# Token stage of an early-fusion block: LayerNorm scale and means folded into the projection weights, per-token scales applied to the product, last transposes taken by column halves

## The chip, the cores and the metric

One Trainium2 chip, one of its cores. The metric is device time of one execution in microseconds (us), lower is better; the time of the kernel before is a median of 3 runs. All data is float32 unless a row says otherwise.

## The reference, cut to what matters

The whole program is a small model: a token stage, an attention block, a mixture-of-experts block, a second attention block and a quantised feed-forward block. The change touches the token stage only, which turns 32 images into 36 patch tokens each, beside one class token and 32 text tokens:

```python
patches = x.reshape(b, C, h, P, w, P)                  # b=32, C=3, h=w=6, P=16
patches = patches.transpose(0, 2, 4, 3, 5, 1).reshape(b, h * w, P * P * C)   # 768 values a patch
z = _layernorm(patches, ln1_g, ln1_b)                  # over the 768
z = jnp.einsum('bnp,pe->bne', z, W_proj) + b_proj      # 768 -> 256
z = _layernorm(z, ln2_g, ln2_b)                        # over the 256
z = jnp.concatenate([cls, z], axis=1) + pos_emb
# _layernorm(x, g, b): (x - mean) * rsqrt(var + 1e-5) * g + b
```

(The feature order of the patches in the kernel is channel, row, pixel; the weight rows are loaded to match.)

## The kernel before

Everything runs in blocks that all engines leave together. The first block makes constants, the second is `tokens`, the third `attention`. Inside a block each engine has its own program, written out by hand, and the engines meet only at semaphores; every engine runs its own list strictly in order. So the end of `tokens` is the end of its slowest chain, and `attention` starts after it.

The image rows lie with (patch row, sample) on partitions: `img_hi` holds patch rows 0 to 3 (128 partitions), `img_lo` rows 4 and 5 (64 partitions). A column of patches w (of 6) is a stripe of 16 pixels in each of 48 rows. The stage does this:

1. SyncE (SP) issues the six image loads, then the text, then weights for `attention`. ScalarE (ACT) issues the projection weights `tok_w` and eight small loads (L136 to L145).
2. VectorE (DVE) takes mean and variance of each patch (L206, L210) for hi, then lo; GpSimd (POOL) makes (var + eps)^-0.5 (L180, L182).
3. DVE writes normalised patches `xn` = (x - mean) * rstd, twelve instructions (L220).
4. For each pair of patch columns w = 0, 1, 2 (384 tokens): TensorE (PE) turns the 768 features in six steps c of four transposes (L272: two of 128x128 and two of 64x64), into two PSUM banks in turn; ACT (L154) and DVE (L228) take turns to copy them to `tok_xt` with gain and shift of the first LayerNorm. Then PE multiplies: two halves e of the 256 outputs, six matmuls each, 384 columns wide (L281). ACT copies each product to `tok_zt`, outputs on partitions, adding the projection's bias (L162).
5. After all three, for eight groups q of four samples: PE turns `tok_zt` back, eight transposes (L291), so that the 36 tokens lie on partitions; DVE takes statistics (L235, L240); POOL makes the scale (L192, L194); DVE makes -mean*rstd (L254); ACT normalises (L170); DVE multiplies by the gain (L246); POOL adds shift and position and writes the result `H` (L186). `tok_zn` has two buffers, so ACT of group q waits for POOL of group q-2.

The profile counts a float32 matmul of the source as two instructions and a transpose as one.

Of the kernel before, what the change touches and what calls it, by code (L numbers as in the profile page):

```python
# [12 lines left out]
F32 = mybir.dt.float32  # L13
# [9 lines left out]
NB = 32  # L23
# [34 lines left out]
def tokens(nc, k, ins):  # L58

    with ExitStack() as ctx:  # L60
        sb = lambda n, s, d=F32: ctx.enter_context(nc.sbuf_tensor(n, s, d))
        used = []
        sem = lambda n: used.append(ctx.enter_context(nc.semaphore(n))) or used[-1]

        img = [sb("img_hi", [128, ROWS, 96]), sb("img_lo", [64, ROWS, 96])]
        size = [128, 64]
        xn = [sb("xn_hi", [128, SIDE, ROWS * PIX]), sb("xn_lo", [64, SIDE, ROWS * PIX])]
        wt = sb("tok_w", [128, 2, 3, D])
        g1 = sb("tok_g1", [128, 2, 3])
        b1 = sb("tok_b1", [128, 2, 3])  # L70
        bp = sb("tok_bproj", [128, 2])
        g2 = sb("tok_g2", [NPT, D])
        pos = sb("tok_pos", [NPT, D])
        b2 = sb("tok_b2", [NPT, D])
        cls = sb("tok_cls", [1, D])
        pos0 = sb("tok_pos0", [1, D])
        st = [sb(f"tok_st{g}", [size[g], SIDE, 2, 6]) for g in range(2)]
        mv = [sb(f"tok_mv{g}", [size[g], SIDE, 2]) for g in range(2)]
        rs = [sb(f"tok_rs{g}", [size[g], SIDE]) for g in range(2)]
        xt = [sb(f"tok_xt{i}", [128, 6, 384]) for i in range(2)]  # L80
        zt = sb("tok_zt", [128, 2, NB, NPT])
        st2 = sb("tok_st2", [NPT, NB, 6])
        mv2 = sb("tok_mv2", [NPT, NB, 2])
        rs2 = sb("tok_rs2", [NPT, NB])
        zn = [sb(f"tok_zn{i}", [NPT, 4, D]) for i in range(2)]
        s_img = [sem("s_img_hi"), sem("s_img_lo")]
        s_w = sem("s_tok_w")
        s_col = sem("s_tok_columns")
        s_row = sem("s_tok_rows")
        s_txt = sem("s_txt")  # L90
        s_crow = sem("s_cls_row")
        s_cls = sem("s_cls_stored")
        s_st = sem("s_tok_stats")
        s_mv = sem("s_tok_meanvar")
        s_ve = sem("s_tok_vareps")
        s_rs = sem("s_tok_rstd")
        s_xn = sem("s_tok_xn")
        s_tp = sem("s_tok_transposed")
        s_te = [sem("s_tok_xt_by_act"), sem("s_tok_xt_by_dve")]
        s_z = sem("s_tok_z")  # L100
        s_ze = sem("s_tok_z_evacuated")
        s_zt = sem("s_tok_z_tokens")
        s_st2 = sem("s_tok_stats2")
        s_mv2 = sem("s_tok_meanvar2")
        s_ve2 = sem("s_tok_vareps2")
        s_rs2 = sem("s_tok_rstd2")
        nmr = sb("tok_nmr", [NPT, NB])
        s_nmr, s_zn, s_zg, s_pos = (sem(f"s_tok_{n}") for n in ("nmr", "zn", "zn_g", "tokens"))
        zero = sb("zero", [92, 6 * D])
        s_zero = sem("s_zero")  # L110
# [22 lines left out]
        @block.scalar  # L133
        def _(act):
            row = lambda n: ins[n].rearrange("(a d) -> a d", a=1)
            act.dma_start(wt[:], ins["L0_tok_W_proj"].rearrange("(h p c) e -> p h c e", h=2, c=3)).then_inc(s_w, 16)  # L136
            act.dma_start(g1[:], ins["L0_tok_ln1_g"].rearrange("(h p c) -> p h c", h=2, c=3)).then_inc(s_col, 16)
            act.dma_start(b1[:], ins["L0_tok_ln1_b"].rearrange("(h p c) -> p h c", h=2, c=3)).then_inc(s_col, 16)
            with nc.allow_non_contiguous_dma(reason="256 numbers, once"):
                act.dma_start(bp[:], ins["L0_tok_b_proj"].rearrange("(e p) -> p e", e=2)).then_inc(s_col, 16)  # L140
            act.dma_start(g2[:], row("L0_tok_ln2_g").broadcast_to([NPT, D])).then_inc(s_row, 16)
            act.dma_start(b2[:], row("L0_tok_ln2_b").broadcast_to([NPT, D])).then_inc(s_row, 16)
            act.dma_start(pos[:], ins["L0_tok_pos_emb"][0, 1:NPT + 1, :]).then_inc(s_row, 16)
            act.dma_start(pos0[:], ins["L0_tok_pos_emb"][0, 0:1, :]).then_inc(s_row, 16)
            act.dma_start(cls[:], ins["L0_tok_cls_token"][0, 0:1, :]).then_inc(s_row, 16)  # L145
            act.wait_ge(s_col, 48)
            for w in range(3):
                for c in range(0, 6, 2):
                    n = 6 * w + c
                    act.wait_ge(s_tp, n + 1)  # L150
                    if w >= 2:
                        act.wait_ge(s_z, 2 * (w - 1))

                    act.activation(xt[w % 2][:, c, :], bk[c % 2][:, 0:384], ACT.Identity,  # L154
                                   bias=b1[:, c % 2, c // 2:c // 2 + 1],
                                   scale=g1[:, c % 2, c // 2:c // 2 + 1]).then_inc(s_te[0], 1)
                for e in range(2):
                    act.wait_ge(s_z, 2 * w + e + 1)
                    src = bk[2 + e][:, 0:384].rearrange("p (w h b) -> p w h b", w=2, h=SIDE)
                    for v in range(2):  # L160
                        dst = zt[:, e].rearrange("p b (h w) -> p w h b", w=SIDE)[:, 2 * w + v]
                        i = act.activation(dst, src[:, v], ACT.Identity, bias=bp[:, e:e + 1])  # L162
                    i.then_inc(s_ze, 1)
            for q in range(NB // 4):
                act.wait_ge(s_nmr, q + 1)
                if q >= 2:
                    act.wait_ge(s_pos, q - 1)
                for j in range(4):
                    b = 4 * q + j
                    i = act.activation(zn[q % 2][:, j, :], bk[2 * (q % 4) + j // 2][0:NPT, D * (j % 2):D * (j % 2) + D],  # L170
                                       ACT.Identity, bias=nmr[:, b:b + 1], scale=rs2[:, b:b + 1])
                i.then_inc(s_zn, 1)

        @block.gpsimd
        def _(pool):
            attention_zeros(pool, k)
# [6 lines left out]

            def positions(q):
                pool.wait_ge(s_zg, q + 1)
                pool.tensor_tensor(k.H[0:NPT, 4 * q:4 * q + 4, :], zn[q % 2][:],  # L186
                                   pos[:].unsqueeze(1).broadcast_to([NPT, 4, D]), ALU.add).then_inc(s_pos, 1)

            for q in range(NB // 4):
                pool.wait_ge(s_mv2, q + 1)  # L190
                v = rs2[:, 4 * q:4 * q + 4]
                pool.tensor_scalar(v, mv2[:, 4 * q:4 * q + 4, 1], EPS, None, ALU.add).then_inc(s_ve2, 1)  # L192
                pool.wait_ge(s_ve2, q + 1)
                pool.tensor_tensor(v, v, k.mhalf[0:NPT, 0:4], ALU.pow).then_inc(s_rs2, 1)  # L194
                if q >= 2:
                    positions(q - 2)
            positions(NB // 4 - 2)
            positions(NB // 4 - 1)

        @block.vector  # L200
        def _(dve):
            for g in range(2):
                dve.wait_ge(s_img[g], 64 if g == 0 else 32)
# [8 lines left out]
            dve.wait_ge(s_row, 80)  # L212
            dve.tensor_tensor(cls[:], cls[:], pos0[:], ALU.add).then_inc(s_crow, 1)
            dve.tensor_tensor(pos[:], pos[:], b2[:], ALU.add).then_inc(s_crow, 1)
            dve.wait_ge(s_rs, 2)
            for w in range(SIDE):
                for g in range(2):
                    v = img[g][:, :, PIX * w:PIX * w + PIX]
                    o = xn[g][:, w, :].rearrange("p (r x) -> p r x", x=PIX)
                    i = dve.tensor_scalar(o, v, mv[g][:, w, 0:1], rs[g][:, w:w + 1], ALU.subtract, ALU.mult)  # L220
                i.then_inc(s_xn, 1)
            dve.wait_ge(s_col, 48)
            for w in range(3):
                for c in range(1, 6, 2):
                    dve.wait_ge(s_tp, 6 * w + c + 1)
                    if w >= 2:
                        dve.wait_ge(s_z, 2 * (w - 1))
                    dve.tensor_scalar(xt[w % 2][:, c, :], bk[c % 2][:, 0:384],  # L228
                                      g1[:, c % 2, c // 2:c // 2 + 1], b1[:, c % 2, c // 2:c // 2 + 1],
                                      ALU.mult, ALU.add).then_inc(s_te[1], 1)  # L230
            def stats(q):

                dve.wait_ge(s_zt, q + 1)
                for j in range(4):
                    i = dve.bn_stats(st2[:, 4 * q + j, :],  # L235
                                     bk[2 * (q % 4) + j // 2][0:NPT, D * (j % 2):D * (j % 2) + D])
                i.then_inc(s_st2, 1)
                dve.wait_ge(s_st2, q + 1)
                for j in range(4):
                    i = dve.bn_aggr(mv2[:, 4 * q + j, :], st2[:, 4 * q + j, :])  # L240
                i.then_inc(s_mv2, 1)
# [2078 lines left out]
```

## Time and profile before

| | |
|---|---|
| median of 3 runs | 1132.26 us (1130.33 to 1134.56) |
| profiled execution, its own time | 1131.56 us |
| its span in the profile | 1129.8 us |
| first statistics of the image start | 19.24 us |
| first transpose starts | 36.64 us |
| last instruction of the token stage starts, lasts | 130.65 us, 2.33 us |
| first instruction of `attention` starts | 135.11 us |

Times inside the profile are us from the start of the span. PE, PEld (weight loads of PE), DVE, ACT, POOL are engines; a name with q (ACTq) is the engine's queue of issued DMAs. "ps" is PSUM.

### The profile page before, as it was taken

The page shows a single profiled execution, that of the slowest core. Times are in us where ns is not written, and L with a number is a line of the kernel's source. Part 1 is how long each engine was busy: PE and PEld are TensorE (multiplying, and loading weights), DVE is VectorE, ACT ScalarE, POOL GpSimd, SP SyncE. Part 2 cuts the span into 40 slices and gives each one's busy share as a digit, 9 for nine tenths or more (in the row PEclk, how much of TensorE's full clock was granted, in tenths as well). Part 3 has the DMA queues.
Part 4 walks back from the last instruction along what each step waited for, and adds up shares of the span by engine and source line. Part 5 has one row for each costly group of instructions (what it writes and reads, how often), then busy time and mean ns, then how long its engine had stood idle before and what let it go on. Part 6 is the DMA issues. An engine that isn't in the chain of part 4 may idle for free. (4 is left out here: it accounts for less than half of the span.)

```text
span 1129.8 us, 22311 instructions
## 1 busy us (share of the span) xinstructions
PE 891.1 (79%) x7790; PEld 743.3 (66%) x7790; DVE 677.7 (60%) x1672; ACT 509.6 (45%) x1111; POOL 391.5 (35%) x379
## 2 busy tenths in 40 slices
PE   0695089999996452999963999999999999956766
PEld 0353067777775442788843998999989999953334
DVE  3417668888883750221113667777777777646867
ACT  0123346666662361111113555565655656437654
POOL 2006634545441583900005535354453524200000
PEclk9978589999996555999985899999999999986769
DMA  9400000000000713554400000000000000000002
GB/s 184 122 7 0 1 2 2 1 0 0 0 0 2 239 45 101 179 181 148 143 21 16 16 1 12 1 10 6 2 8 0 6 0 0 2 1 1 1 11 70
DMA packets 33077, 43.55 MB, mean 39 GB/s; under 512 B 8944, under 2 KB 27394, under 8 KB 33028
## 3 DMA queue, kind: packets, MB, share of 16 engines
q1 hardware_dynamic: 23536, 33.67, 10.1%
q0 software_dynamic: 8256, 8.34, 2.8%
q10 hardware_dynamic: 1236, 0.91, 0.4%
q8 instruction: 29, 0.48, 0.2%
q14 instruction: 20, 0.16, 0.0%
HBM read 34.21 MB, written 9.04 MB: 38 GB/s over the span
## 5 line engine op out<-in xcount | busy, mean ns | idle before, releaser
L1440 ACT ACTIVATE ta_o_hi<-ps 128x276 fp32r<-128x276 f32 x256 | 98.9, 403 | 146.7 <-PE ps L1366 146.7
L1383 PE MATMUL ps<-ta_o_hi,tied_w_hi 128*128 128x276 f32 x512 | 159.5, 311 | 0.0
L1587 DVE TENSOR_TENSOR ta_o_lo<-ps,ta_o_hi 128x276 fp32r<-128x276 f32 x256 | 105.3, 445 | 88.0 <-ACT ta_o_hi L1440 87.0
L1384 PE MATMUL ps<-ta_o_lo,tied_w_hi 128*128 128x276 f32 x512 | 148.6, 290 | 0.0
L1385 PE MATMUL ps<-ta_o_hi,tied_w_lo 128*128 128x276 f32 x512 | 148.5, 290 | 0.0
L1713 POOL TENSOR_TENSOR ta_e<-ta_e,ta_rc 69x552 f32<-69x552 f32 x64 | 70.9, 1108 | 163.4 <-DVE ta_rc L1573 163.2
L1383 PEld LDWEIGHTS ps<-ta_o_hi,tied_w_hi 128*128 128x128 f32 x512 | 97.2, 190 | 5.7 <-issue 3.9
L717 POOL TENSOR_TENSOR at_e<-at_e,at_rc 69x552 f32<-69x552 f32 x64 | 69.5, 1106 | 80.8 <-DVE at_rc L675 80.8
L1384 PEld LDWEIGHTS ps<-ta_o_lo,tied_w_hi 128*128 128x128 f32 x512 | 97.3, 190 | 0.0
L1385 PEld LDWEIGHTS ps<-ta_o_hi,tied_w_lo 128*128 128x128 f32 x512 | 96.8, 189 | 0.0
L1364 PE MATMUL ps<-ta_at_hi,ta_xhi 69*128 69x276 f32 x256 | 79.0, 308 | 5.5 <-DVE H L1593 3.8
L1365 PE MATMUL ps<-ta_at_lo,ta_xhi 69*128 69x276 f32 x256 | 75.6, 295 | 0.0
L1366 PE MATMUL ps<-ta_at_hi,ta_xlo 69*128 69x276 f32 x256 | 75.5, 295 | 0.0
L1170 DVE TENSOR_SCALAR ex_h<-ps 128x276 f32<-128x276 f32 x32 | 14.3, 446 | 97.1 <-PE ps L1100 97.1
L1100 PE MATMUL ps<-ex_xT,w 128*128 128x276 f32 x256 | 64.7, 408 | 0.8 <-DVE ex_xT L1157 0.8
L560 ACT ACTIVATE at_et<-ps 69x552 f32<-69x552 f32 x64 | 39.9, 623 | 51.7 <-PE ps L479 51.7
L1114 PE MATMUL ps<-ex_h,w 128*128 128x276 f32 x256 | 61.4, 398 | 1.9 <-DVE ex_h L1170 1.4
L1100 PEld LDWEIGHTS ps<-ex_xT,w 128*128 128x128 f32 x256 | 49.7, 197 | 12.2 <-DVE ex_xT L1157 1.1
L1114 PEld LDWEIGHTS ps<-ex_h,w 128*128 128x128 f32 x256 | 48.0, 190 | 13.5 <-issue 3.3
L1364 PEld LDWEIGHTS ps<-ta_at_hi,ta_xhi 69*128 69x128 f32 x256 | 49.3, 193 | 10.4 <-issue 7.9
L1579 DVE TENSOR_TENSOR ta_at_lo<-ps,ta_at_hi 69x276 fp32r<-69x276 f32 x128 | 50.5, 433 | 8.8 <-ACT ta_at_hi L1440 6.7
L672 DVE TENSOR_REDUCE at_sum<-at_e 69x8 f32<-69x552 f32 x64 | 44.7, 698 | 16.9 <-ACT at_e L588 16.7
(257 smaller groups left out, 2122.9 us busy)
## 6 DMA issues: line engine op xcount, KB each, us to landing
w<-in_L_ffn_W SPq DMA_DIRECT2D x16, 1024.0 KB, 8.0
ex_tied_w<-in_L_attn_weight POOLq DMA_DIRECT2D x4, 1024.0 KB, 9.6
img_hi<-in_x SPq DMA_DIRECT2D x4, 576.0 KB, 11.5
expert_rows<-zero SPq DMA_DIRECT2D x4, 552.0 KB
ex_x<-expert_rows SPq DMA_DIRECT2D x8, 276.0 KB
expert_outputs<-ex_y SPq DMA_DIRECT2D x8, 276.0 KB
img_lo<-in_x SPq DMA_DIRECT2D x2, 576.0 KB, 18.2
out<-H SPq DMA_DIRECT2D x8, 144.0 KB
```

Of the source, the lines that this page charges most:

```text
L717: pool.tensor_tensor(e, e, rc[u][:].unsqueeze(2).broadcast_to([NT, 8, NT]), ALU.mult).then_inc(s_nrm, 1)
L1100: x = pe.matmul(bk[2 + f % 2][:, 0:CAP], k.w1[q][:, c, 128 * f:128 * f + 128], xT[q][:, c, :], start=(c == 0), stop=(c == 1))
L1114: x = pe.matmul(bk[4 + c][:, 0:CAP], k.w2[q][:, f, 128 * c:128 * c + 128], hid[q][:, f, :], start=(f == 0), stop=(f == NF - 1))
L1364: pe.matmul(o, x_hi, a_hi, start=True, stop=False)
L1365: pe.matmul(o, x_hi, a_lo, start=False, stop=False)
L1366: pe.matmul(o, x_lo, a_hi, start=False, stop=True).then_inc(s_av, 1)
L1383: pe.matmul(o, w_hi, o_hi, start=(g == 0 and t == 0), stop=False)
L1384: pe.matmul(o, w_hi, o_lo, start=False, stop=False)
L1385: x = pe.matmul(o, w_lo, o_hi, start=False, stop=(g == 3 and t == 7))
L1440: return act.activation(dst, src, ACT.Copy)
L1587: dve.tensor_tensor(ol[g % 2][:, :, c, o:o + NT], vb[:, j, 0:CW].rearrange("p (h t) -> p h t", h=4), oh[g % 2][:, :, c, o:o + NT], ALU.sub ...
L1713: pool.tensor_tensor(e, e, rc[EB[u]][:].unsqueeze(2).broadcast_to([NT, 8, NT]), ALU.mult).then_inc(s_nrm, 1)
```

## The change

- **Weights.** `tok_w` is loaded by SP ahead of the images, no longer by ACT. DVE multiplies it by the gain of the first LayerNorm, takes each row's mean over the 256 outputs and subtracts it, and subtracts the column mean over the 768 inputs, which PE makes with a matrix of 1/768. The result `wq` removes both means by itself. The DVE does this before its image statistics, and waits for the weights and for both columns `g1`, `b1` first.
- **Shift.** PE multiplies the raw weights by `b1` (twelve matmuls of one column); with the bias this gives a column `cc`, from which its mean is taken (`cm`, `cz`). PE also turns the position rows once.
- **Patches.** ACT copies raw patches to `xw` (twelve copies of 768) in place of DVE's L220. The turned patches are copied plainly, by ACT alone for w = 0, by ACT and DVE in turn for w = 1, 2, through three banks.
- **First scale.** DVE writes diagonal matrices of rstd; PE multiplies ones by them, which gives every partition the row of scales (`rb`); DVE multiplies the product by it (`scaled`).
- **Second LayerNorm.** ACT squares the product plus `cz`; PE sums it over outputs with matmuls whose moving operand is one column of 1/256; DVE adds eps, POOL raises to -0.5, PE spreads the result by a broadcast stationary operand times the identity; DVE does (z + cz) * scale, then * gain + position into `zt`. This runs for w while w+1 is turned and projected.
- **Last turn.** 16 groups: four transposes each, first all samples for half e = 0, then e = 1, through six banks; ACT and DVE copy alternate groups to `H`. Steps L235 to L254, L170 and L186 are gone.
- `ln2_g` and `ln2_b` are loaded as columns of 256 single numbers.

The core of the diff, instructions by engine ("..." marks what is left out):

```diff
 sync:
+            sp.dma_start(wt[:].rearrange("p (h c) e -> p h c e", h=2),
+                         ins["L0_tok_W_proj"].rearrange("(h p c) e -> p h c e", h=2, c=3)).then_inc(s_w, 16)
             for hh in range(SIDE):
...
 scalar:
-            act.dma_start(wt[:], ins["L0_tok_W_proj"]...).then_inc(s_w, 16)
+            act.dma_start(split(g1), by_rows("L0_tok_ln1_g")).then_inc(s_gb, 16)
+            act.dma_start(split(b1), by_rows("L0_tok_ln1_b")).then_inc(s_gb, 16)
+                for t, n in ((bp, "L0_tok_b_proj"), (g2, "L0_tok_ln2_g"), (b2, "L0_tok_ln2_b")):
+                    act.dma_start(t[:], ins[n].rearrange("(e p) -> p e", e=2)).then_inc(s_col, 16)
...
+            for w in range(SIDE):
+                patch(0, w)
+            patch(1, 0)
+            patch(1, 1)
+            for c in range(6):
+                xt_copy(0, c)
+                if 1 <= c < 5:
+                    patch(1, c + 1)
             for w in range(3):
+                act.wait_ge(s_rp, w + 1)
+                act.activation(rb[:, w, :], bk[rows_bank[w]][:, 0:TW], ACT.Copy).then_inc(s_rb, 1)
+            act.wait_ge(s_cz, 1)
+            for w in range(1, 3):
+                xt_copy(w, 0)
+                squared(w - 1, 0)
+                xt_copy(w, 2)
+                squared(w - 1, 1)
+                xt_copy(w, 4)
+            squared(2, 0)
+            squared(2, 1)
+            for q in range(0, NB // 2, 2):
+                act.wait_ge(s_back, q + 1)
+                act.activation(h_of(q), bk[q % 6][0:NPT, :]..., ACT.Copy).then_inc(s_he[0], 1)
 vector:
+            dve.wait_ge(s_w, 16)
+            dve.wait_ge(s_gb, 32)
+            dve.tensor_tensor(wq[:], wt[:], over_e(g1[:]), ALU.mult).then_inc(s_wg, 1)
+            dve.tensor_reduce(wm[:], wq[:], X, ALU.add).then_inc(s_wc, 1)
+            dve.tensor_scalar(wm[:], wm[:], -1.0 / D, None, ALU.mult).then_inc(s_wc, 1)
+            dve.tensor_tensor(wq[:], wq[:], over_e(wm[:]), ALU.add).then_inc(s_wg, 1)
+            dve.wait_ge(s_cs, 1)
+            dve.tensor_tensor(wq[:], wq[:], bk[4][:, 0:D]..., ALU.subtract).then_inc(s_wq, 1)
+            dve.wait_ge(s_img[0], 64)
+            stats(0)
+            dve.wait_ge(s_c, 1)
+            dve.wait_ge(s_col, 48)
+            dve.tensor_tensor(cc[:], bk[3][:, 0:2], bp[:], ALU.add).then_inc(s_cc, 1)
...
+            dve.wait_ge(s_img[1], 32)
+            stats(1)
...
+            scaled(0, 0)
+            scaled(0, 1)
+            for w in range(1, 3):
+                for c in (1, 3, 5):
+                    xt_copy(w, c)
+                variance(w - 1)
+                normal(w - 1)
+                scaled(w, 0)
+                scaled(w, 1)
+            variance(2)
+            normal(2)
+            for q in range(1, NB // 2, 2):
+                dve.tensor_copy(h_of(q), bk[q % 6][0:NPT, :]...).then_inc(s_he[1], 1)
 tensor:
+            for n in range(FE):
+                i = pe.matmul(bk[4][:, 0:D], per_pd[:], wq[:, n, :], start=(n == 0), stop=(n == FE - 1))
+            i.then_inc(s_cs, 1)
+            for e in range(2):
+                for n in range(FE):
+                    i = pe.matmul(bk[3][:, e:e + 1], wt[:, n, half(e)], b1[:, n:n + 1], ...)
...
+            pe.wait_ge(s_cc, 1)
+            pe.matmul(bk[7][:, 0:2], per_pd[:], cc[:], start=True, stop=True).then_inc(s_cm, 1)
+            turn(0)
+            project(0, 0)
+            for w in range(3):
+                rstd_rows(w)
+            project(0, 1)
+            for w in range(1, 3):
+                turn(w)
+                variance(w - 1)
+                project(w, 0)
+                rstd2_rows(w - 1)
+                project(w, 1)
+            variance(2)
+            rstd2_rows(2)
+            for q in range(NB // 2):
+                e, b = q // (NB // 4), 4 * (q % (NB // 4))
+                if b == 0:
+                    pe.wait_ge(s_z, 5 + e)
+                for j in range(4):
+                    i = pe.transpose(bk[q % 6][0:NPT, 128 * j:128 * j + 128], zt[:, e, b + j, :], k.ident[:])
+                i.then_inc(s_back, 1)
```

`variance(w)` on PE is three blocks of 128 tokens times two halves, six matmuls of one column; `rstd_rows(w)` two matmuls, 256 and 128 columns; `rstd2_rows(w)` three of 128 columns. `normal(w)` on DVE is, per half, one instruction of 384 and two of 192.

## Rows read from the trace of the kernel before

**Rows 1.** The page's 40 slices (28 us each): TensorE's granted clock.
```profile
PEclk9978589999996555999985899999999999986769
```

**Rows 2.** Timeline of the token stage: start us, us, engine, line, what, idle before.
```profile
19.24 5.61 DVE L206 BATCH_NORM_STATS2 tok_st<-img_hi 128x6 f32<-128x384 f32 x12 [19.24 <-DMA img_hi<-in_x]
...
36.64 0.44 PE L272 MATMUL ps<-ident,xn_hi 128*128 128x128 f32 x1 [36.64 <-DVE xn_lo L220]
...
46.99 9.78 PE L281 MATMUL ps<-tok_xt,tok_w 128*128 128x384 f32 x24 [0.86 <-DVE tok_xt L228]
...
56.60 0.27 PE L272 MATMUL ps<-ident,xn_hi 128*128 128x128 f32 x1
...
63.55 10.03 PE L281 MATMUL ps<-tok_xt,tok_w 128*128 128x384 f32 x24 [0.82 <-issue]
...
91.51 3.67 PE L291 MATMUL ps<-ident,tok_zt 128*36 128x128 f32 x32 [1.04 <-ACT tok_zt L162]
```

**Rows 3.** Timeline, last normalisation and the start of attention.
```profile
105.41 1.87 DVE L254 SCALAR_TENSOR_TENSOR tok_nmr<-tok_mv,tok_rs 36x4 f32<-36x4 f32 x1
...
110.07 1.87 DVE L254 SCALAR_TENSOR_TENSOR tok_nmr<-tok_mv,tok_rs 36x4 f32<-36x4 f32 x1
...
130.65 2.33 POOL L186 TENSOR_TENSOR H<-tok_zn,tok_pos 36x1024 f32<-36x1024 f32 x1 [1.16 <-DVE tok_zn L246]
135.11 0.16 DVE L697 TENSOR_REDUCE at_parity<-head_mask 128x2 f32<-128x8 f32 x1 [4.54 <-PEq L50]
```

**Rows 4.** DMA issues of the stage: KB each, us from issue to landing.
```profile
tok_w<-in_L_tok_W_proj ACTq DMA_DIRECT2D x1, 768.0 KB, 5.5
...
tok_b<-in_L_tok_ln_b ACTq DMA_DIRECT2D x1, 3.0 KB, 20.1
tok_bproj<-in_L_tok_b_proj ACTq DMA_DIRECT2D x1, 1.0 KB, 22.7
```

**Rows 5.** Timeline of ACT's queue: when the small column loads are issued.
```profile
3.36 0.56 ACTq L138 DMA_DIRECT2D tok_b<-in_L_tok_ln_b  x1
3.95 0.93 ACTq L140 DMA_DIRECT2D tok_bproj<-in_L_tok_b_proj  x1
```

**Rows 6.** Groups by line and shape, DVE: busy us, mean ns.
```profile
L1825 DVE TENSOR_REDUCE ml_sg<-mw_g 128x6 f32<-128x1536 f32 x1 | 1.7, 1735 | 0.0
...
L2172 DVE TENSOR_TENSOR H<-H,ml_dn 69x1024 f32 x4 | 4.9, 1221 | 0.6
...
L1163 DVE COPY ex_y<-ps 92x512 f32<-92x512 f32 x8 | 5.5, 686 | 11.4 <-PE ps L1126 11.4
```

**Rows 7.** Timeline of PE: wide matmuls, transposes, matmuls of eight columns.
```profile
43.25 0.47 PE L272 MATMUL ps<-ident,xn_hi 128*128 128x128 f32 x1
...
43.95 0.47 PE L272 MATMUL ps<-ident,xn_hi 128*128 128x128 f32 x1
...
109.33 1.89 PE L291 MATMUL ps<-ident,tok_zt 128*36 128x128 f32 x8 [3.29 <-ACT tok_zn L170]
...
156.44 3.58 PE L454 MATMUL ps<-at_wv,at_hT 128*69 128x256 f32 x8
...
375.56 3.90 PE L826 MATMUL ps<-rt_w,rt_xT 128*69 128x8 f32 x32
```

**Rows 8.** Groups by line and shape, ACT and POOL: busy us, mean ns.
```profile
L560 ACT ACTIVATE at_et<-ps 69x552 f32<-69x552 f32 x64 | 39.9, 623 | 51.7 <-PE ps L479 51.7
...
L560 ACT ACTIVATE at_hT<-ps 128x276 f32<-128x276 f32 x16 | 6.4, 400 | 1.0 <-PE ps L439 0.4
...
L710 POOL TENSOR_TENSOR at_rs<-at_rs,minus_half 69x2 f32<-69x2 f32 x16 | 11.1, 693 | 30.5 <-DVE at_rs L647 30.5
...
L182 POOL TENSOR_TENSOR tok_rs<-tok_rs,minus_half 128x6 f32<-128x6 f32 x1 | 1.4, 1371 | 0.1
```

**Rows 9.** Windows: length, busy us (instructions) by engine, granted clock, DMA share, GB/s.
```profile
61.00:63.50 2.50, 1.74 (x6) 0.86 (x5) 0.69 (x2) 0.67 (x1) 0.00 (x0) 0.50 0.00 0
63.50:67.50 4.00, 3.95 (x6) 2.19 (x7) 0.00 (x0) 0.00 (x0) 0.00 (x0) 0.50 0.01 2
67.50:73.00 5.50, 5.50 (x18) 3.31 (x17) 0.00 (x0) 0.96 (x2) 0.00 (x0) 0.98 0.01 3
```

More of the change, by code:

```diff
@@ L79, in tokens @@
         rs = [sb(f"tok_rs{g}", [size[g], SIDE]) for g in range(2)]
-        xt = [sb(f"tok_xt{i}", [128, 6, 384]) for i in range(2)]
+        rb = sb("tok_rstd_rows", [128, 3, TW])
+        xt = two("tok_xt", [128, FE, TW])
+        tz = two("tok_z_centred", [128, 2, TW])
+        sq = sb("tok_z_squared", [128, 2, TW])
+        uz = sb("tok_z_normal", [128, 2, TW])
+        r2 = sb("tok_rstd2", [128, 9])
         zt = sb("tok_zt", [128, 2, NB, NPT])
-        st2 = sb("tok_st2", [NPT, NB, 6])
-        mv2 = sb("tok_mv2", [NPT, NB, 2])
@@ L84, in tokens @@
-        rs2 = sb("tok_rs2", [NPT, NB])
-        zn = [sb(f"tok_zn{i}", [NPT, 4, D]) for i in range(2)]
+        zero = sb("zero", [92, 6 * D])
         s_img = [sem("s_img_hi"), sem("s_img_lo")]
[L87 to L95, printed above, removed]
@@ L109, in tokens @@
-        zero = sb("zero", [92, 6 * D])
-        s_zero = sem("s_zero")
-        bk = k.bank
+        s_gb, s_col, s_w, s_pos, s_cl, s_txt, s_crow, s_cls, s_zero, s_one = (
+            sem(f"s_tok_{n}") for n in ("gain_and_shift", "columns", "w", "pos", "cls", "txt", "cls_row", "cls_stored", "zeroed", "ones"))
+        s_st, s_mv, s_ve, s_rs, s_rp, s_rb = (
+            sem(f"s_tok_{n}") for n in ("stats", "meanvar", "vareps", "rstd", "rstd_rows_ps", "rstd_rows"))
+        s_wg, s_wc, s_wq, s_c, s_cc, s_cm, s_cz, s_cs, s_pT, s_pos2 = (
+            sem(f"s_tok_{n}") for n in ("w_gained", "w_step", "w_centred", "shift_ps", "shift", "shift_mean",
+                                        "shift_centred", "colsum", "pos_turned", "pos_columns"))
@@ new lines, in tokens @@
+        s_tp = sem("s_tok_turned")
+        s_te = [sem("s_tok_xt_by_act"), sem("s_tok_xt_by_dve")]
+        s_y, s_t, s_sq, s_vr, s_v2, s_r2, s_b2, s_u, s_z, s_back = (
+            sem(f"s_tok_{n}") for n in ("y", "scaled", "squared", "var", "vareps2", "rstd2", "rstd2_rows", "normal",
+                                        "z", "tokens"))
+        s_he = [sem("s_tok_h_by_act"), sem("s_tok_h_by_dve")]
+        bk = k.bank
+        varc = lambda w: bk[3][:, 448 + 3 * w:448 + 3 * w + 3]
+        rows_bank = (6, 7, 3)
@@ L134, in _ @@
         def _(act):
[L135 to L138, printed above, removed]
+            by_rows = lambda n: ins[n].rearrange("(h p c) -> p h c", h=2, c=3)
@@ L142, in _ @@
[L142 to L146, printed above, removed]
-            for w in range(3):
[L148 to L163, printed above, removed]
@@ new lines, in squared, with patch @@
+            def squared(w, e):
+                act.wait_ge(s_t, 2 * w + e + 1)
+                if w >= 1:
+                    act.wait_ge(s_vr, w)
+                act.activation(sq[:, e, :], tz[w % 2][:, e, :], ACT.Square, bias=cz[:, e:e + 1]).then_inc(s_sq, 1)
+            def patch(g, w):
+                if w == 0:
+                    act.wait_ge(s_img[g], 64 if g == 0 else 32)
+                act.activation(xw[g][:, w, :].rearrange("p (r x) -> p r x", x=PIX), img[g][:, :, PIX * w:PIX * w + PIX],
+                               ACT.Copy).then_inc(s_xw[g], 1)
@@ L174, in _ @@
+            squared(2, 0)
+            squared(2, 1)
+            for q in range(0, NB // 2, 2):
+                act.wait_ge(s_back, q + 1)
+                act.activation(h_of(q), bk[q % 6][0:NPT, :].rearrange("p (b d) -> p b d", b=4), ACT.Copy).then_inc(s_he[0], 1)
         @block.gpsimd
         def _(pool):
+            pool.memset(per_pd[:], 1.0 / (FE * 128)).then_inc(s_one, 1)
+            pool.memset(per_d[:], 1.0 / D).then_inc(s_one, 1)
+            pool.memset(one[:], 1.0).then_inc(s_one, 1)
@@ L222, in _ @@
[L222 to L241, printed above, removed]
@@ L259, in _ @@
         @block.tensor
         def _(pe):
-            pe.wait_ge(s_w, 16)
-            for w in range(3):
-                pe.wait_ge(s_xn, 2 * w + 2)
+            half = lambda e: slice(128 * e, 128 * e + 128)
+            pe.wait_ge(s_one, 3)
+            pe.wait_ge(s_wg, 2)
+            for n in range(FE):
+                i = pe.matmul(bk[4][:, 0:D], per_pd[:], wq[:, n, :], start=(n == 0), stop=(n == FE - 1))
+            i.then_inc(s_cs, 1)
+            for e in range(2):
+                for n in range(FE):
+                    i = pe.matmul(bk[3][:, e:e + 1], wt[:, n, half(e)], b1[:, n:n + 1], start=(n == 0), stop=(n == FE - 1))
@@ L264, in _, with turn @@
+            i.then_inc(s_c, 1)
+            pe.wait_ge(s_pos, 16)
+            for e in range(2):
+                i = pe.transpose(bk[6][:, NPT * e:NPT * e + NPT], pos[:, half(e)], k.ident[0:NPT, 0:NPT])
+            i.then_inc(s_pT, 1)
+            pe.wait_ge(s_cc, 1)
+            pe.matmul(bk[7][:, 0:2], per_pd[:], cc[:], start=True, stop=True).then_inc(s_cm, 1)
+            def turn(w):
                 for c in range(6):
                     n = 6 * w + c
-                    if n >= 2:
-                        pe.wait_ge(s_te[c % 2], (n - 2) // 2 + 1)
+                    if n >= 3:
+                        wait_xt(pe, n - 3)
@@ L284, in _, with project @@
-            pe.wait_ge(s_ze, 6)
-            for q in range(NB // 4):
-                if q >= 4:
-                    pe.wait_ge(s_zn, q - 3)
-                for j in range(4):
-                    for e in range(2):
-                        o = D * (j % 2) + 128 * e
-                        i = pe.transpose(bk[2 * (q % 4) + j // 2][0:NPT, o:o + 128], zt[:, e, 4 * q + j, :],
-                                         k.ident[:])
-                i.then_inc(s_zt, 1)
+            def project(w, e):
+                if w == 0 and e == 0:
+                    pe.wait_ge(s_wq, 1)
+                if w >= 1:
+                    pe.wait_ge(s_t, 2 * (w - 1) + e + 1)
+                for c in range(6):
+                    if e == 0:
+                        wait_xt(pe, 6 * w + c)
+                    i = pe.matmul(bk[4 + e][:, 0:TW], wq[:, 3 * (c % 2) + c // 2, half(e)], xt[w % 2][:, c, :],
+                                  start=(c == 0), stop=(c == 5))
+                i.then_inc(s_y, 1)
@@ new lines, in rstd_rows @@
+            def rstd_rows(w):
+                if w == 0:
+                    pe.wait_ge(s_dg, 2)
+                    pe.wait_ge(s_pos2, 1)
+                    pe.wait_ge(s_cz, 1)
+                rows = bk[rows_bank[w]][:, 0:TW].rearrange("p (v t) -> p v t", v=2)
+                for g in range(2):
+                    i = pe.matmul(rows[:, :, 128 * g:128 * g + size[g]], one[0:size[g], :], dg[g][:, 2 * w:2 * w + 2, :],
+                                  start=True, stop=True)
+                i.then_inc(s_rp, 1)
@@ new lines, in variance, with rstd2_rows @@
+            def variance(w):
+                pe.wait_ge(s_sq, 2 * w + 2)
+                if w == 0:
+                    pe.wait_ge(s_rb, 3)
+                for b in range(3):
+                    for e in range(2):
+                        i = pe.matmul(varc(w)[:, b:b + 1], sq[:, e, 128 * b:128 * b + 128], per_d[:], start=(e == 0),
+                                      stop=(e == 1))
+                i.then_inc(s_vr, 1)
+            def rstd2_rows(w):
+                pe.wait_ge(s_r2, w + 1)
+                if w == 2:
+                    pe.wait_ge(s_u, 2)
+                for b in range(3):
+                    i = pe.matmul(bk[6 + w % 2][:, 128 * b:128 * b + 128],
+                                  r2[:, 3 * w + b:3 * w + b + 1].broadcast_to([128, 128]), k.ident[:], start=True,
+                                  stop=True)
+                i.then_inc(s_b2, 1)
```

184 lines of the change are left out of this document (105 added, 79 removed).

## The prediction, made before the changed kernel was run

> **What bounds the kernel now.** I read the page's slices first. The clock line [rows 1] shows a low stretch in slices 2 to 4, 28 to 140 us, where the token stage ends and attention begins. The chain of waits on the page covers only the last few per cent, so it says nothing here; I took the timeline of 0 to 140 us instead, and from it the instants at which the stage passes from one kind of work to the next [rows 2]. Image statistics start at 19.24, when the hi images have landed; the first transpose starts at 36.64; the three projections start at 46.99, 63.55 and (same length, same gap) 80.25, the last ends at 90.5; the turn back starts at 91.51. Then comes the long part: a period of 4.66 us per group of four samples (110.07 - 105.41), until POOL ends at 130.65 + 2.33 = 133.0 [rows 3]. In that period PE works 1.9 us and DVE and POOL are full; it is a chain over three engines, not a busy PE. Attention's first instruction is at 135.11, and it depends on the whole stage by the block's end. So what the stage ends earlier, the program ends earlier; nothing behind it has its own clock: its DMAs are issued by its own blocks.
>
> So the sum goes in four pieces of the stage, before: up to the first turn 36.6; turn and projection 0 up to 56.8; pairs w = 1 and 2, 16.9 each (turn 56.60 to 63.55 is 6.95, projection 10.03) up to 90.5; the end, 42.5.
>
> **Piece 1, to the first turn.** DVE now starts with the weights, and needs `g1` and `b1`. In the old order `tok_w` lands 5.5 after its issue at 2.38, at 7.9; `b1` lands 20.1 after 3.36, at 23.5; the bias column at 3.95 + 22.7 = 26.65 [rows 4, 5]. These 12-byte and 4-byte pieces crawl beside the images: 23.5 - 7.9 = 15.6 us for `g1` and `b1`, 7.8 each, and 3.2 for the next, beside smaller pieces of text. Now `g1` goes beside `tok_w` (about 8) and `b1` beside the images: 8 + 7.8, and 0.7 for the later issue, 16.5. Bounds: 14, or 23.5 as before. Then on DVE: the product of 1536 elements, by 1.221 for 1024 (1.75 with its fixed part; 1.83 in proportion), the reduce of 1536 at 1.73, a tiny one, the sum 1.75 [rows 6]; with gaps 5.7, at 22.2. PE: six matmuls of 256 columns are 12 instructions; eight took 3.58 [rows 7], 0.43 each at the low rate: 5.3 with the handover, 27.5. The subtraction 1.9: 29.4. Statistics of hi 5.6 and their aggregation 0.6: 35.6, ten us later than before. The shift columns: 24 instructions of one column, no such row; the nearest is 32 with eight columns and a 69-wide load in 3.90, 0.122 each [rows 7]; in proportion to 128 wide 0.226, 5.4 in all, done at 33 behind DVE's statistics. If that cover is gone (0.34 each, 8.2), DVE waits 0.3. The columns of bias, gain and shift (3.1 to 7.8 each after `b1`) land by about 30, five us ahead of use. `cc` and its mean on PE: 0.8. First turn at **36.4**, against 36.6: what DVE saves on L220 and on waiting for lo pays for the weights. The lo statistics and the diagonals (to about 46) now run beside the turn and are wanted only after the first half projection, at 51.
>
> ACT's twelve patch copies: 276 elements cost 0.400 and 552 cost 0.623 [rows 8], so 768 cost 0.82 and 384 cost 0.49. Eight run from 19.2 to 27.2 beside DVE's weights; four stand inside the first turn, 0.49 + 0.82 = 1.31 a step, under PE's step of 1.40. If PE ran at the full clock there, ACT would set the step; nothing is lost.
>
> **Piece 2.** A step of the turn is two pairs of 0.70 (43.95 - 43.25) at the low rate [rows 7]; 12 pairs are 8.4, with no table load and three banks: 44.9. Before, this took 10.3. Projection 0: 9.8 as before, plus `rstd_rows`, 384 columns three times, 2.1 at the full rate, and 0.2 of handovers: **57.0**, even with 56.8.
>
> **Piece 3, each of w = 1 and 2.** Before 16.9. `variance(w-1)` adds 12 instructions of one column, 2.7 by the same 0.226, of which 0.8 fill the wait for the last `tok_xt`; `rstd2_rows` adds 6 of 128 columns, 1.0. Sum 19.7 each, **96.4**, against 90.5. Bounds of the one-column instructions: 0.122 (1.5 a group) to 0.34 (4.1). By the Trainium skill, "TensorE: Matmul & The Clock Gate", section "LDWEIGHTS (loading the stationary operand)", a load takes its columns over 1.2 GHz, 107 ns for 128; the trace has 122 ns for only 69 columns of float32, about twice that rule; by the page the sum would be 4 us lower, by the row it is as above. DVE does per pair three copies, `normal` (2.8) and `scaled` (1.1), about 5.6 of 19.7, and POOL's power (0.7 to 1.37 [rows 8]) stands behind 5.9 us of half projection. Neither holds PE, except that if `normal` were over 3.9 the `scaled` of the next half would be late by the difference.
>
> **Piece 4, from 96.4.** `scaled` and squares of the last half 1.4; variance 1.6 to 2.7, I take 1.8; eps 0.3; power 0.9; `rstd2_rows` 1.0; `normal` of half 0 1.4: 103.2. Then 64 transposes. In groups of eight they took 1.89, 0.23 each [rows 7], in the first 32 only 0.115 [rows 2]. The clock decides. In the middle it was at 0.50 at the end of the turn, still in the first 4 us of the projection, and 0.98 after it [rows 9]: it fell during transposes and rose during wide matmuls, every time. The early transposes of [rows 7] have the same durations as those at 0.50 (what the profile grants there early on does not fit its own durations, I go by these). Here seven us of thin work and then only transposes precede, so 0.23: 15.0. The copies of 36x512 (0.59 on ACT, 0.686 on DVE [rows 6, 8]), alternate, 0.7 behind 0.93 of PE a group, and only the last shows: **118.9**. Against 133.0: -14.1. The end costs 22.5 in place of 42.5.
>
> Sum: -0.2 + 0.4 + 5.7 - 20.0 = -14.1. The profiled execution took 1131.56 (its span 1129.8 and 1.8 around it), 0.7 under the median shown; 1132.26 - 14.1 is **1118**. Its own range, from the one-column prices (-3, +4) and `b1` (-2, +3), is 1113 to 1123.
>
> **Rivals.**
> - *The small columns hold the front.* If `b1` lands at 20 to 23.5 as before, every us goes to the end, because statistics of hi stand behind the weights on DVE and the turn behind `cc` on PE: +3.5 to +7, 1121.5 to 1125. For it: its 20.1 us in the trace. Against: `tok_w` no longer stands ahead in the same queue. 0.16.
> - *Thin instructions are cheap*, near 0.12: 1114 to 1115. The row is only 69 wide. 0.12.
> - *The last turn runs at the full clock:* 64 times 0.115 is 7.4, so 7.5 less, 1111. For it: the first 32 of before did; against: they came 1 us after a projection, these 7 us. 0.07.
> - *DVE or ACT becomes the bound in the pairs* (strided writes of `normal`, squares between copies): 2 to 4 us a pair, 1122 to 1126. DVE's 5.6 of 19.7 speaks against. 0.10.
> - *The other side: the clock never rises.* The thin matmuls and waits now lie between the wide ones. If every piece ran at the low rate, the projections would take 15.4 in place of 9.9 (three times 5.5), turns 1 and 2 2.2 more each, the rows of scales 4, variances 1.5: +26, 1144. It decides from about half of that, 14 us. Against: 12 wide instructions in a row are 7.7 us at the low rate, and the clock rose after 4 us of them [rows 9]. 0.04.
> - Likeliest as summed: 0.51.
>
> **Numbers.** The measurement tells this kernel from itself to about 0.5%, 5.7 us. The range 1110 to 1127 takes in the likeliest, most of the columns, the thin and full-clock cases and the DVE case, some 0.85. Under 1126.6: 0.87; to 1137.9: 0.09 (late columns together with a busy DVE, or half of the clock's case); above: 0.04.
>
> **What would show it.** DVE's first instruction at 16 to 17, released by the load of `b1`; first transpose of patches near 36.4; projections' starts 45, 68 and 87 or so; one-column matmuls at 0.2 to 0.25 an instruction; the first transpose back near 103 and at 0.23 each; the last write of `H` near 119 and attention 2.1 after. Wrong it becomes if DVE waits long for `s_gb` or `s_col`, if the granted clock is 0.50 through the projections or full in the last turn, or if stages after the tokens change length.

## The result, and the profile after

The changed kernel takes 1103.24 us (median of 4, 1101.61 to 1105.59) against 1131.3 for the one before (4 runs): ratio 0.9751, 95% interval 0.9719 to 0.9784, 28 us less. The forecast was 1118 with a range of 1110 to 1127. The direction was right, the size half of what was measured.

The profiled execution took 1102.08, span 1100.3. Its timeline, read at the same instants as [rows 2] and [rows 3] (start us, us, engine, line, what, idle before):

```profile
8.04 1.76 DVE L250 TENSOR_TENSOR tok_w_centred<-tok_w,tok_g 128x1536 f32<-128x1536 f32 x1 [8.04 <-DMA tok_b<-in_L_tok_ln_b]
...
13.74 4.78 PE L338 MATMUL ps<-tok_w_centred,tok_one_768th 128*128 128x256 f32 x12 [13.74 <-DVE tok_w_centred L256]
18.35 2.73 PE L342 MATMUL ps<-tok_b,tok_w 128*128 128x1 f32 x24
...
18.55 1.75 DVE L258 TENSOR_TENSOR tok_w_centred<-tok_w_centred,ps 128x1536 f32<-128x1536 f32 x1 [4.96 <-PE ps L338]
...
20.23 5.61 DVE L241 BATCH_NORM_STATS2 tok_st<-img_hi 128x6 f32<-128x384 f32 x12
...
26.10 0.42 PE L346 MATMUL ps<-ident,tok_pos 36*128 36x36 f32 x2 [5.01 <-DMA tok_pos<-in_L_tok_pos_emb]
...
26.96 0.45 PE L361 MATMUL ps<-ident,tok_patch_hi 128*128 128x128 f32 x1
...
47.70 0.27 PE L361 MATMUL ps<-ident,tok_patch_hi 128*128 128x128 f32 x1
...
82.30 4.04 PE L373 MATMUL ps<-tok_xt,tok_w_centred 128*128 128x384 f32 x12
...
93.70 10.03 PE L428 MATMUL ps<-ident,tok_zt 128*36 128x128 f32 x64 [1.67 <-DVE tok_zt L311]
...
103.77 0.68 DVE L329 COPY H<-ps 36x512 f32<-36x512 f32 x1 [0.19 <-PE ps L428]
108.15 0.16 DVE L831 TENSOR_REDUCE at_parity<-head_mask 128x2 f32<-128x8 f32 x1 [3.69 <-PEq L50]
```

The first line holds most of the surprise: DVE begins with the weights at 8.04, released by the column `b1`, where the forecast has 16.5. The subtraction is done at 20.3, just after the hi images are in, so the weights cost their statistics only one us (20.23 against 19.24). The loads of this kernel, in the order of their issue; the small ones are `g1`, `b1`, the bias column and the columns of `ln2_g` and `ln2_b` (KB, us from issue to landing):

```profile
tok_w<-in_L_tok_W_proj SPq DMA_DIRECT2D x1, 768.0 KB, 5.0
...
tok_g<-in_L_tok_ln_g ACTq DMA_DIRECT2D x1, 3.0 KB, 5.0
tok_b<-in_L_tok_ln_b ACTq DMA_DIRECT2D x1, 3.0 KB, 5.0
tok_bproj<-in_L_tok_b_proj ACTq DMA_DIRECT2D x1, 1.0 KB, 12.6
tok_g<-in_L_tok_ln_g ACTq DMA_DIRECT2D x1, 1.0 KB, 18.7
tok_b<-in_L_tok_ln_b ACTq DMA_DIRECT2D x1, 1.0 KB, 21.3
```

With issues at 2.39 (weights and `g1`), 2.90, 3.46, 3.98 and 4.50 they land at 7.4, 7.4, 7.9, 16.1, 22.7 and 25.8. The pieces of the forecast, worked out from these instants (82.30 + 4.04 = 86.34 is the end of the last projection, 103.77 + 0.68 = 104.45 the end of the stage):

| piece, us | before | forecast | measured |
|---|---|---|---|
| 1, to the first transpose | 36.6 | 36.4 | 27.0 |
| 2, turn and projection of pair 0 | 20.2 | 20.6 | 20.7 |
| 3, pairs 1 and 2 | 33.7 | 39.4 | 38.6 |
| 4, the end | 42.5 | 22.5 | 18.1 |
| stage, sum | 133.0 | 118.9 | 104.45 |
| to attention's first instruction | 2.1 | 2.1 | 3.7 |
| from there to the end of the span | 994.7 | 994.7 | 992.2 |

Of the 14 us missed in the stage, 9.4 are piece 1 and 4.4 piece 4. The gap to attention took 1.6 back. The last line, 2.5 less, is within scatter: a second profiled execution of the changed kernel has 995.1 there (span 1103.5, attention from 108.35). The pieces scatter too. In that second execution the first transpose starts at 28.08, and in six others whose kernels have the same front it lies between 27.0 and 27.9.

What the clock did, in windows of the changed kernel (length, busy us of PE, PEld, DVE, ACT, POOL, granted clock, DMA share, GB/s):

```profile
26.96:31.00 4.04, 4.04 (x13) 2.12 (x13) 3.84 (x11) 1.64 (x3) 1.29 (x1) 0.50 1.11 260
...
93.70:97.00 3.30, 3.30 (x16) 2.44 (x17) 1.99 (x4) 1.11 (x2) 0.00 (x0) 0.50 0.00 0
97.00:99.30 2.30, 2.30 (x13) 1.67 (x12) 0.94 (x2) 0.67 (x2) 0.00 (x0) 0.50 0.00 0
...
100.00:104.00 4.00, 3.73 (x35) 3.10 (x32) 2.96 (x5) 2.79 (x5) 0.00 (x0) 1.00 0.00 0
```

The last turn starts at half clock, as forecast, with 16 transposes in 3.3 us. Then, with nothing on PE but transposes, the clock rises at about 99.5, and 35 take 3.73 us. In the second execution it rises earlier, after 3.3 us of transposes and not 5.8, and the same turn is 1.3 shorter:

```profile
95.19 8.74 PE L428 MATMUL ps<-ident,tok_zt 128*36 128x128 f32 x64 [1.67 <-DVE tok_zt L311]
```

### The profile page after: what moved, and what is told of

It reads as the page before. It is cut to its first block and busy times, and to the rows that moved or that the text cites. A ratio compares the mean times of both kernels' runs of the same rounds, so it can differ in the third digit from the quotient of the medians.

```text
span 1100.3 us, 22481 instructions
## 1 busy us (share of the span) xinstructions
PE 907.1 (82%) x7896; PEld 760.1 (69%) x7896; DVE 659.4 (60%) x1633; ACT 507.3 (46%) x1099; POOL 359.8 (33%) x361
## 5 line engine op out<-in xcount | busy, mean ns | idle before, releaser
L1498 PEld LDWEIGHTS ps<-ta_at_hi,ta_xhi 69*128 69x128 f32 x256 | 49.1, 192 | 10.6 <-issue 8.1
```

Source lines behind the costliest of these rows:

```text
L1498: pe.matmul(o, x_hi, a_hi, start=True, stop=False)
```

## The experiments

Totals stand against 1103.24; where less than 3 us matter, against the changed kernel run again beside the other (last group: 1104.14).

**The shift column third in ACT's queue.**

```diff
-            act.dma_start(split(b1), by_rows("L0_tok_ln1_b")).then_inc(s_gb, 16)
...
                 act.dma_start(bp[:], ins["L0_tok_b_proj"]...).then_inc(s_col, 16)
+                act.dma_start(split(b1), by_rows("L0_tok_ln1_b")).then_inc(s_gb, 16)
```

> The column of shifts b1 is issued third in ACT's queue, after the bias column; all else as in the changed kernel (1103.24). Theory A, what a small load costs depends on what it runs beside: g1 and the bias column run beside the weights, b1 beside the images (the bias column, third in the changed kernel, landed at 16.1). DVE then starts at about 16.1 in place of 8.0, the first turn of patches at about 35.1 in place of 27.0, and the time is 8 us more, 1111. Theory B, these loads are quick wherever they stand because ACT's queue no longer carries the 768 KB: b1 lands by 10 and the time grows by 2 at most, under 1106.

1112.43 (2 runs), 9.2 more, of which the stage shows 7.8 (attention from 115.9). Its timeline: DVE's first instruction, and the first transpose, 7.9 later than 26.96:

```profile
16.09 1.76 DVE L251 TENSOR_TENSOR tok_w_centred<-tok_w,tok_g 128x1536 f32<-128x1536 f32 x1 [16.09 <-DMA tok_b<-in_L_tok_ln_b]
...
34.87 0.46 PE L362 MATMUL ps<-ident,tok_patch_hi 128*128 128x128 f32 x1
```

And its DMA issues (KB, us to landing):

```profile
tok_w<-in_L_tok_W_proj SPq DMA_DIRECT2D x1, 768.0 KB, 4.5
...
tok_bproj<-in_L_tok_b_proj ACTq DMA_DIRECT2D x1, 1.0 KB, 5.5
tok_b<-in_L_tok_ln_b ACTq DMA_DIRECT2D x1, 3.0 KB, 12.5
```

DVE's start is theory A's to a tenth of a us; the total is a us over it. The second small load of the queue lands in 5.5, beside the weights; the third takes 12.5, beside the images. Taken by itself this run changes two things together, the place in the queue and what runs beside it; the next one separates them. The 7.9 are also the price of one shared semaphore: DVE's first product reads `g1` only, but it waits for `g1` and `b1` together, and the first reader of `b1` is PE, at 18.35 in the changed kernel, after 16.09. Two separate waits were not tried.

**The weights by ACT again, ahead of the columns.**

```diff
-            sp.dma_start(wt[:].rearrange(...), ...).then_inc(s_w, 16)
...
+            act.dma_start(wt[:].rearrange(...), ...).then_inc(s_w, 16)
             act.dma_start(split(g1), by_rows("L0_tok_ln1_g")).then_inc(s_gb, 16)
```

> The projection weights are issued by ACT ahead of g1 and b1, as in the kernel before; the images are first in SP's queue. Theory A (loads of few bytes crawl beside the images, and the weights kept them behind in the queue): b1 lands at about 23.5 as before, the first turn of patches starts at about 42.5, the time is 15 to 16 us more, 1118 to 1119. This would be what the forecast's rival of late columns gave. Theory B: b1 by 10, the time within 2 us of 1103.

1121.2 (2 runs), 18 more, 2 over theory A's 1119; the stage shows 15.3 of it (attention from 123.4), the rest is within the scatter of the later blocks. Its timeline and its loads:

```profile
23.25 1.76 DVE L250 TENSOR_TENSOR tok_w_centred<-tok_w,tok_g 128x1536 f32<-128x1536 f32 x1 [23.25 <-DMA tok_b<-in_L_tok_ln_b]
...
42.27 0.45 PE L361 MATMUL ps<-ident,tok_patch_hi 128*128 128x128 f32 x1
```

```profile
tok_w<-in_L_tok_W_proj ACTq DMA_DIRECT2D x1, 768.0 KB, 5.5
...
tok_g<-in_L_tok_ln_g ACTq DMA_DIRECT2D x1, 3.0 KB, 13.6
tok_b<-in_L_tok_ln_b ACTq DMA_DIRECT2D x1, 3.0 KB, 19.8
```

So the one line that moves the weights' load to the other queue is worth more than half of the whole change: without it the new kernel is 10 us faster than the old one (0.9911, 95% interval 0.9882 to 0.9940), not 28. What it buys is hardly the weights, which land at 7.9 here and at 7.4 in the changed kernel, but the columns behind them. With issues at 2.85 and 3.36, `g1` lands at 16.5 and `b1` at 23.2. Those are, within half a us, the times at which the third and the fourth small load land in the changed kernel (16.1 and 22.7): while the images move, a small load lands at about 16 and the next at about 23, whichever they are. So the place among the small loads does not set the price. No run changed what runs beside them in any other way.

**All second normalisations after the last projection.** Three buffers for `tz`, and

```diff
-                variance(w - 1)
                 project(w, 0)
-                rstd2_rows(w - 1)
                 project(w, 1)
-            variance(2)
-            rstd2_rows(2)
+            for w in range(3):
+                variance(w)
+                rstd2_rows(w)
```

with ACT's squares and DVE's `variance` and `normal` moved alike.

> Squares, variance, scale rows and normal of all three pairs stand after the last projection instead of beside the next pair (a third buffer for the scaled product). Theory A, the gain of the new end is in its form (no bouncing of eight groups between three engines), not in running beside the projections: each pair loses 2.7 + 0.8 us on PE, 7.1 in all, the last turn's first transpose comes some 9 us later after the last projection (about 16.5 in place of 7.4), net +2 to +4, 1105 to 1107. Theory B, it is the overlap that pays: +10 or more, over 1113.

1108.53 (2 runs), 5.3 more; attention from 111.4, 3.3 later. Nearer to theory A: of the 24 us that the end became shorter, running it beside the projections gives 3 to 5. The last turn begins 16.4 after the last projection, where 16.5 was expected. No run takes the rest apart; the timelines put it down to the form. The old end handed eight groups round PE, DVE, POOL, DVE, ACT, DVE, POOL at 4.66 us each [rows 3]; the new one makes one such round per 384 tokens (in this run 3.4 and 5.6 us from variance to variance: 80.71, 84.07, 89.70), and the 16 last groups need one engine after PE.

**The last turn twice.**

```diff
+                    for r in range(2):
                         i = pe.transpose(bk[q % 6][0:NPT, 128 * j:128 * j + 128], zt[:, e, b + j, :], k.ident[:])
```

> Each of the 64 transposes of the last turn is done twice in a row into the same place, the result is the same. Theory A, the clock rises once in a dense run of these transposes (in the changed kernel after 5.8 us, 0.21 us each before and 0.109 after) and stays: the second half costs 0.109 each, 64 more are 7.0 us, 1110 in all, granted clock 1.00 to the end. Theory B, transposes do not hold the clock and it falls back to 0.50 some 4 to 5 us after its rise, as it does in the turns of patches: +10 to +13, 1113 to 1116.

1109.63 (1 run), 6.4 more. The 128 transposes took 16.1 us, from 95.2. Windows of that kernel:

```profile
96.00:98.00 2.00, 2.00 (x12) 1.45 (x10) 0.55 (x2) 0.59 (x1) 0.00 (x0) 0.50 0.00 0
98.00:100.00 2.00, 2.00 (x14) 1.59 (x13) 0.68 (x1) 0.00 (x0) 0.00 (x0) 0.67 0.00 0
...
104.00:108.00 4.00, 4.00 (x39) 3.60 (x37) 1.48 (x3) 1.29 (x3) 0.00 (x0) 1.00 0.01 4
```

The clock rises at 99.3, in the run of transposes, and stays up for 12 us of it. That they cannot hold it, which the turns of patches suggest, is not so here. Those turns are not uniform either: when one starts at 1.00 the clock falls 3 to 5 us into it in most cases, but in this run and in the one with the norms at the end the turn of pair 1 passed through its 5.5 us at 1.00.

**A busy tail.**

```diff
+            warm(2)
             variance(2)
+            warm(1)
             rstd2_rows(2)
+            warm(2)
# warm(n): n times
+                    pe.matmul(bk[2][:, 0:TW], wq[:, c, 0:128], xt[0][:, c, :], start=True, stop=True)
```

> Five extra wide matmuls (384 columns, ten instructions, their output is not read) fill PE's waits between the last projection and the last turn: two ahead of variance(2), one after it, two after the scale rows. Theory A, the clock fell because PE had only thin work and waits there (0.50 at 90.3 to 99.3): with it kept at 1.00 the scale rows take 0.8 in place of 1.65 and the last turn 7 to 8 in place of 10.0, 3 to 4 us less, 1099 to 1100. Theory B, the last turn pulls the clock down by itself: it starts fast, falls after 4 to 5 us, and 1 to 2 us are won at most; if the extra matmuls are themselves late, nothing.

1103.88 (4 runs), no gain. Yet its end is shorter: from the end of the last projection to the end of the transposes 7.36 + 10.03 became 6.7 + 7.16, 3.5 less; against the changed kernel's second execution (7.36 + 8.74) it is 2.2 less. Attention starts 2.6 earlier than 108.15, as this execution's projections ended 1.0 later:

```profile
91.36 0.94 PE L403 MATMUL ps<-ident,tok_rstd 128*128 128x128 f32 x6 [0.43 <-POOL tok_rstd L232]
...
93.97 7.16 PE L435 MATMUL ps<-ident,tok_zt 128*36 128x128 f32 x64 [0.38 <-DVE tok_zt L311]
...
105.55 0.16 DVE L838 TENSOR_REDUCE at_parity<-head_mask 128x2 f32<-128x8 f32 x1 [3.69 <-PEq L50]
```

The clock was at 1.00 in every window from 83 to 104. From attention on, this execution took 997.3. So it was run again, below.

**A busy front.** Ten matmuls of 256 columns ahead of `pe.wait_ge(s_pos, 16)`.

> Ten extra matmuls of 256 columns (output not read) fill PE's wait for the position rows (21.1 to 26.1) ahead of the first turn of patches. Theory A, clock: the first turn starts at 1.00 and does about nine of its twelve pairs at 0.46 in place of 0.70, held back by ACT at 1.31 a step: 1 to 2 us less, about 1101.5. Theory B: the turn is at 0.50 whatever stood before, no change.

1102.88 (4 runs), 0.4 less, not resolved. The first turn did start at full clock and took 6.5 in place of 8.4; but the extra matmuls end at 27.1, 0.7 after the shift column is ready (26.4), so the turn started at 27.53, and project(0) started only 1.3 us earlier, at 33.99. The first half projection took 6.09 in place of 5.52; it took 6.09 in the changed kernel's second execution as well, so that is no price of the busy front. Attention starts 2.2 earlier in this execution (105.9). Of this 1.3 is the last turn, at 8.74, again as in that second execution, and the profiled execution is the shortest of the four (1099.45; the others 1102.83 to 1103.80). The total does not resolve what is left.

**Clears of semaphores split over four engines**, and **eighteen more to clear**.

```diff
-            for s in used:
+            for s in used[0::4]:
                 sp.sem_clear(s)
# and used[1::4] by ACT, used[2::4] by DVE, used[3::4] by PE
```

> The clearing of used semaphores after each of the blocks, by SP alone, is split over SP, ACT, DVE and PE. Theory A: the gap from the last write of H to attention's first instruction (3.7 us in the changed kernel with 46 semaphores, 2.1 before with 28) is the clears, about 0.085 each: it falls to 1.0 to 1.5, and the four other places that clear gain one to three us each, 6 to 10 us less in all, 1094 to 1097. Theory B, the gap is the block's barrier and instruction fetch: no change, or slightly slower for one more engine in the block.

> Eighteen unused semaphores more are cleared after the token stage. Theory A (clears set the gap): the gap from the last write of H to attention's first instruction grows from 3.7 to 5.3 us, the time by 1.6. Theory B (barrier or fetch): the gap stays at 3.7.

Split: 1097.84 (4 runs), 5.4 less than the changed kernel (6.3 less than its repeat, 1104.14), a little under the 6 to 10 expected, or at its edge. Eighteen more: 1106.63 (1 run), too few for its total to count. The idle column of attention's first instruction, split and then with 64 semaphores:

```profile
107.31 0.16 DVE L846 TENSOR_REDUCE at_parity<-head_mask 128x2 f32<-128x8 f32 x1 [1.95 <-PEq L50]
```

```profile
109.98 0.16 DVE L833 TENSOR_REDUCE at_parity<-head_mask 128x2 f32<-128x8 f32 x1 [4.68 <-PEq L50]
```

Against 3.69 with 46 by one engine. Eighteen more cost 1.0, 0.055 each, less than the 1.6 expected, so by this price, an estimate from one pair of executions, 46 clears are 2.5 of the gap's 3.7. The split agrees: one engine clears at most 12 in place of 46, by the estimate 1.9 less, and the gap fell by 1.74. But the change from 2.1 to 3.7 is explained by them only to 1.0; what the other 0.6 is stays open. One difference is that POOL wrote last before, and DVE does now.

**All three together, and two kernels again.**

> The extra matmuls ahead of the first turn and in the tail, and the split clears, together. Attention's first instruction came at 108.15 in the changed kernel, at 105.9 with the busy front, 105.5 with the busy tail, and the clears' gap fell by 1.75. If these add, it comes at 101.5 to 102, and with what the other clears gave (some 3 us over the four later places) the time is 9 to 10 us under the changed kernel run beside it. If the clock's gains are given back later (theory B: a busier TensorE early costs clock in the later stages, as the 1103.9 of the busy tail against 1103.2 could mean), it is 5 us under it, no more than the split clears alone.

> The changed kernel itself, unchanged, as the measure for the run beside it on the same chip: 1102 to 1105.

> The busy tail a second time, beside the changed kernel. Theory A (its stage ends 2.6 us earlier and the later stages only scatter by 1 to 3 us between executions): 1.5 to 3.5 us under the changed kernel run beside it. Theory B (given back later): within 1 us of it, with a stage from tied attention on that is again 2 us longer.

All three: 1093.51 (5 runs, 0.9674 of before, 0.9656 to 0.9692), 10.6 under the changed kernel beside it, 1104.14 (5 runs, ratio 0.9774); the fastest version here. They do not add in the stage: attention from 104.2, where 101.5 to 102 was expected; with the busy front the projections' end did not come earlier (86.6). The rest of the gain is in the later blocks, which clear too: from attention on they take 987.5 here and 987.4 with the split alone, against 992.2 and 995.1 in the changed kernel. Busy tail again: 1103.15 (5 runs), 1.0 under. In its profiled execution, the shortest of its five (1099.89), attention starts at 104.8, 3.5 earlier than in the changed kernel's beside it, 1.0 of which is an earlier first turn; the rest is 993.4. So neither theory holds cleanly: the total shows 1 of the 3 us. From attention on, two executions of the changed kernel differ by 2.9 and two of the busy tail by 3.9, so these runs cannot tell a gain given back from scatter. The scatter goes with the core's mean granted clock: of the nine executions of the changed kernel the shortest had the highest (1101.61 at 0.884), the longest the lowest (1106.18 at 0.874).

## Why the prediction was wrong, by its own steps

**What bounds the stage** was right: the stage ended 28.5 earlier, attention began 27.0 earlier, and the program ended 28 earlier, the last us of it within scatter.

**Piece 1 failed at "`g1` goes beside `tok_w` (about 8) and `b1` beside the images: 8 + 7.8".** Both went beside the weights; `b1` landed at 8.0 and not 16.5, and the chain behind it, which was priced within a us (12.2 for the weights: 8.04 to 20.3), moved as a whole, 9.4 at the first transpose. The step allowed only one small load beside the weights. The trace before had no small load beside the weights in another queue, so there was no row for it, and no row was given for the lower bound of 14; a bound from the row that it did have is the weights' own landing, 7.9, and that is where it came out. The price of 7.8 beside images was right: in the first experiment the load in third place landed at 16.09, in the changed kernel the bias column, third there, at 3.46 + 12.6 = 16.1. The forecast gave the later columns five us of margin, and that went: they had landed by 25.8 and the position rows by 26.1, and DVE came to them at 26.4. A chain that began still earlier would soon have waited for these. The rival of late columns had the right mechanism on the wrong side: it is what the second experiment shows, 23.25.

**Piece 2** was right in its sum, 20.7 against 20.6, with two terms off against each other: the rows of scales took 3.0 where 2.1 and 0.2 of handovers stood, the two half projections 9.3 where 9.8 stood. Here too the first turn ran at 0.50 and 0.70 a pair, and the four patch copies between ACT's steps hid.

**Piece 3** was right within 0.8. The one-column matmuls, the price that no row showed, in rows of the changed kernel:

```profile
53.90 2.72 PE L394 MATMUL ps<-tok_one_256th,tok_z_squared 128*128 128x1 f32 x12
...
87.70 1.50 PE L394 MATMUL ps<-tok_one_256th,tok_z_squared 128*128 128x1 f32 x12 [1.37 <-ACT tok_z_squared L185]
```

0.227 each at the granted 0.50, where 0.226 was forecast, and 0.125 at 1.00. The proportion to the width of the load held. By the Trainium skill, "TensorE: Matmul & The Clock Gate", section "LDWEIGHTS (loading the stationary operand)", a load of 128 columns takes 128 / 1.2 = 107 ns. The trace is near that at 1.00 (2.73 / 24 = 0.114 at 18.35) and at twice that at 0.50 (0.227), where the measurement decides.

**Piece 4 failed in its largest term, "so 0.23: 15.0".** It was 10.0: 0.21 each up to 99.5, 0.109 after. The rule drawn from [rows 9], that the clock falls during transposes and rises during wide matmuls, held for most turns of patches, and was carried to another kind of transpose. In the last turn the same clock rose. The 0.23 came from groups of eight that stood behind 3.29 us of idle PE each [rows 7]; the 32 that stood behind one another ran at 0.115 [rows 2]. The Trainium skill, "TensorE: Matmul & The Clock Gate", says in its section "Part 4: PE-mode transpose" that the full clock does not engage in transpose mode. This trace (1.00 from 100 to 104) and the doubled turn do not agree. What differs between the two turns (every other patch transpose has only 64 columns; the last turn's loads are 36 wide) was not tried. The rival "full clock in the last turn" was half true. The terms ahead of it, 6.8, came out at 7.4, with the scale rows at 0.50 (1.65 for 1.0).

**Not in the sum:** 1.6 us of gap to attention, which longer lists of clears explain to two thirds.

**The other rivals.** DVE or ACT did not become the bound in the pairs (`normal` took 2.8, from 82.50 to 85.33, as forecast, under a half projection of 4.0); the clock did rise in every projection; thin instructions were not cheap at low clock. The two misses, 9.4 and 4.4, had the same sign, and the range had taken in neither at full size. Small slips changed nothing: the low stretch of [rows 1] is 56 to 140 us, not 28 to 140; eight in 3.58 are 0.45 each, not 0.43; and the prediction's own range adds up to 1125 at its upper end, not 1123.

## What to carry to other kernels

In this kernel what a load of 256 tiny pieces took followed what stood beside it in the other queue and ahead of it in its own: put those that gate a chain first, beside a short load, and not behind a large one in their own queue. Let each reader wait for its own load only. Where a trace has no row for a position, bound it by the landing of what it would run beside, not by what it cost elsewhere. When a normalisation bounces small groups between engines, look first at larger groups and a last step on a single engine: here the whole new end gave 24 us, and overlapping it 3 to 5 of them.

## What the runs showed of the hardware that was not expected

- 3 KB in 256 pieces of 12 bytes landed 5.0 us after issue beside the weights, 12.5 in third place beside the images, 19.8 behind 768 KB and another such load in its own queue.
- The granted clock rose from 0.50 to 1.00 in a dense run of float32 transposes with a 36-wide load and 128 columns, some 3 to 6 us into it, and stayed up for 12; in turns of patches, with 128 and 64 columns alternating, it mostly fell.
- The gap at a block's end grew by 0.055 us per semaphore cleared by one engine (64 against 46); four engines took it from 3.7 to 1.95.
